# Four chained graph layers: rows turned by DMA in three stages, a stage's loads spread over its units, and its halves in two buffers

**Profiler page.** How to read it: one execution, slowest core, us unless ns; L and a number is a source line. 1 busy time by engine, 2 the same in 40 slices (tenths; PEclk the granted TensorE clock), 3 DMA queues, 4 the chain that set the end, 5 groups by cost and what they waited for, 6 DMA issues and landing times. The chain is left out here.

```text
span 2418.2 us, 36284 instructions
## 1 busy us (share of the span) xinstructions
PE 2243.0 (93%) x13898; PEld 1463.9 (61%) x13898; DVE 1617.1 (67%) x3125; ACT 987.7 (41%) x1699; POOL 52.2 (2%) x108
## 2 busy tenths in 40 slices
PE   5799989999998999999779999988999899999988
PEld 2344446655444555555445589978655799997645
DVE  7877555336457777789786587657543689994377
ACT  2533352322114333334322266556321567773231
POOL 0000000000000000000100000000000000000000
PEclk8899999999998999999989999999999999999999
DMA  2111153111007666563472055325421456661054
GB/s 90 46 46 68 47 156 112 49 37 65 18 1 197 157 150 167 126 168 88 163 154 49 24 198 182 120 89 179 105 42 33 166 208 233 234 210 52 26 132 113
DMA packets 240463, 271.96 MB, mean 112 GB/s; under 512 B 188887, under 2 KB 191451, under 8 KB 240170
## 3 DMA queue, kind: packets, MB, share of 16 engines
q1 hardware_dynamic: 234522, 243.01, 34.5%
q0 software_dynamic: 5776, 26.70, 3.6%
HBM read 202.72 MB, written 21.72 MB: 93 GB/s over the span
## 5 line engine op out<-in xcount | busy, mean ns | idle before, releaser
L841 ACT ACTIVATE room_logit<-room_logit,room_peak 128x1250 f32<-128x1250 f32 x200 | 268.4, 1342 | 337.5 <-DVE room_peak L915 336.4
L915 DVE CUSTOM_DVE_ANT_0 room_logit<-room_logit,room_logc 128x1250 f32<-128x1250 f32 x186 | 270.6, 1455 | 14.0 <-PEq L54 3.5
L781 PE MATMUL ps<-ident,room_logit 128*128 128x128 f32 x1430 | 192.3, 283 | 39.0 <-ACT room_logit L841 20.4
L904 DVE SCALAR_TENSOR_TENSOR room_logit<-room_s_row,room_d_most,room_s_row_fifth 128x1250 f32<-128x1250 f32 x134 | 203.2, 1516 | 11.2 <-PE ps L781 7.4
L781 PEld LDWEIGHTS ps<-ident,room_logit 128*128 128x128 f32 x1430 | 163.9, 145 | 55.0 <-ACT room_logit L841 25.6
L805 PE MATMUL ps<-feat,t3a_pt_hi 128*128 128x128 f32 x1600 | 194.0, 277 | 0.1
L805 PEld LDWEIGHTS ps<-feat,t3a_pt_hi 128*128 128x128 f32 x1600 | 187.3, 194 | 0.5 <-issue 0.3
L807 PE MATMUL ps<-slots,t1a_pt_hi 128*128 128x512 f16 x400 | 152.8, 382 | 2.9 <-DVE t1a_pt_lo L931 1.9
L808 PE MATMUL ps<-slots,t1a_pt_hi 128*128 128x512 f16 x400 | 152.6, 382 | 0.0
L809 PE MATMUL ps<-slots,t1a_pt_lo 128*128 128x512 f16 x400 | 152.6, 382 | 0.0
L805 PE MATMUL ps<-feat,t2a_pt_hi 128*128 128x192 f32 x800 | 138.0, 328 | 0.1
(11 more groups left out here) (390 smaller groups left out, 4989.6 us busy)
## 6 DMA issues: line engine op xcount, KB each, us to landing
room_logc<-logc_d SPq DMA_DIRECT2D x98, 640.0 KB, 4.0
room_logc<-bare_d SPq DMA_DIRECT2D x88, 640.0 KB, 4.1
slots<-in_L_gnn_W_dram SPq DMA_DIRECT2D x42, 256.0 KB, 3.0
room_s_row<-src_rows_d SPq DMA_DIRECT2D x14, 640.0 KB, 5.3
bare_d<-logs SPq DMA_DIRECT2D x10, 640.0 KB, 2.9
logc_d<-logs SPq DMA_DIRECT2D x10, 640.0 KB, 4.2
t2a_logc<-logc_d SPq DMA_DIRECT2D x10, 640.0 KB, 3.9
slots<-in_L_gnn_W_dram SPq DMA_DIRECT2D x12, 384.0 KB, 3.6
```

The source lines that it names most:

```text
L781: mm = pe.transpose(ps[:, k * P:(k + 1) * P], self.logit[:, u % 2, k * P:(k + 1) * P], ident[:])
L841: act.activation(self.logit[:, u % 2, 0:N], self.logit[:, u % 2, 0:N], ACT.Exp, bias=self.peak[:, u % 2:u % 2 + 1], scale=-1.0, accum_out= ...
L904: v.scalar_tensor_tensor(out=self.logit[:, u % 2, 0:N], in0=self.s_row[:, r, 0:N], scalar=self.d_most[:, h, i:i + 1], in1=self.fifth_rows[ ...
L915: v.tensor_tensor_reduce(self.logit[:, u % 2, 0:N], self.logit[:, u % 2, 0:N], self.logc[slot][:, 0:N], -1.0, -2 * NO_EDGE if self.loops e ...
```

**Old kernel.**

| what | value |
|---|---|
| time, median of 3 runs | 2418.13 us (2417.45 to 2425.31) |
| profiled execution, its own time | 2419.97 us |
| its span | 2418.2 us |
| mean granted TensorE clock | 0.973 |
| PE / DVE / ACT busy | 2243.0 / 1617.1 / 987.7 us |
| 100 to 300 us (counting): PE / DVE busy | 197.9 / 138.3 of 200 us, clock 1.00 |
| 1190 to 1250 us (`t1b`): PE / DVE busy, clock, DMA | 48.1 / 49.9 of 60 us, 0.91, 77% |
| 1250 to 1300 us: the same | 34.1 / 35.0 of 50 us, 0.83, 51% |
| 1300 to 1350 us: the same | 50.0 / 29.9 of 50 us, 0.97, 29% |
| 1350 to 1390 us: the same | 37.3 / 20.9 of 40 us, 1.00, 0% |
| 2170 to 2300 us (`l3b`): the same | 124.5 / 57.1 of 130 us, 0.99, 14% |
| `t1b` low half, issue to landing, min / median / max | 3.4 / 5.0 / 16.9 us |
| `t3b` low half, the same | 3.3 / 3.4 / 3.6 us |
| idle time at L807 in the stage of `t1a` | 2.9 us |

**Computes.**

```python
def gat_layer(x, W, att_src, att_dst, bias, src, dst, heads, out_ch):
    h = (x @ W).reshape(n, heads, out_ch)
    e = leaky_relu(a_src(h)[src] + a_dst(h)[dst], 0.2)
    alpha = softmax of e over the edges of each dst
    return segment_sum(alpha * h[src], dst) + bias

x = layernorm(x + block0(x))    # messages: softmax over edges, then two products
x = layernorm(x + block1(x))    # 4 heads of 512, elu, then 1 head of 768
x = layernorm(x + block2(x))    # layer_norm first; 4 heads of 192, then 2 of 96, then Wu
x = layernorm(x + block3(x))    # 8 heads of 128, relu, then 1 head of 768
```

**Modification.** Counts: the turn on TensorE and the copy out of PSUM (`keep`) become one transposing transfer of `count_h`. `Attention`: `p_hi` and `p_lo` have two buffers each, and their semaphores too. The stage of `t1b`: its ring of loaded log counts goes from 4 to 3; rows and weights are issued one unit at a time, each behind the landing of a low half; the weights are split in units 1 to 5; the normed rows are split in SBUF and turned by DMA. `upper(1)` moves from the end of one stage to the start of the next. `l3b`: its rows are split in SBUF and turned by DMA. `act_row`, `v_row` and `sp_row` were there before, for other projections.

```diff
 # counting
                         for i in range(T):
+                            sp.wait_ge(copied, i + 1)
+                            sp.dma_start_transpose(out=count_t[:, i], in_=count_h[:]).then_inc(count_in, 16)
                             sp.wait_ge(masked, i + 1)
...
-                        def turn(b):
-                            pe.wait_ge(copied, b + 1)
-                            if b:
-                                pe.wait_ge(count_in, b)
-                            for k in range(T):
-                                mm = pe.transpose(turned_ps[:, k * P:(k + 1) * P], count_h[:, k * P:(k + 1) * P],
-                                                  ident_h[:])
-                            mm.then_inc(turned, 1)
...
-                        def keep(b):
-                            act.wait_ge(turned, b + 1)
-                            act.activation(count_t[:, b].rearrange("p k s -> p (k s)"), turned_ps,
-                                           ACT.Copy).then_inc(count_in, 1)
 # Attention.highs (low is changed alike)
-                    if u > 1:
-                        act.wait_ge(self.split, NG + u - 1)
-                        act.wait_ge(self.hi_in, 16 * (u - 1))
-                    act.activation(self.p_hi[:], self.logit[:, u % 2], ACT.Copy).then_inc(self.high, 1)
+                    if u > 2:
+                        act.wait_ge(self.split, NG + u - 2)
+                        act.wait_ge(*self.half_in(self.hi_in, u - 2))
+                    act.activation(self.p_hi[:, u % 2], self.logit[:, u % 2], ACT.Copy).then_inc(self.high, 1)
 # the stage of t1b: SyncE
-                        for u in range(T):
-                            att.load_unit(sp, u)
-                            att.cross(sp, u)
-                        nxt.load_logs(sp)
+                        for u in range(T + BEHIND):
+                            if u < T:
+                                att.load_unit(sp, u)
+                                att.cross(sp, u)
+                            if u == T:
+                                nxt.load_logs(sp)
+                            if u >= BEHIND:
+                                lin.sp_row(sp, u - BEHIND)
 # GpSimd
-                        for u in range(2, max(T, lin.KT)):
-                            row_and_weights(u)
+                        for k in range(lin.KT):
+                            pool.wait_ge(*att.half_in(att.lo_in, max(k, 1)))
+                            lin.sp_weights(pool, ins["L2_gnn_W1"], k)
...
+                            row(k + 2)
+                        for u in range(lin.KT + 2, T):
+                            pool.wait_ge(*att.half_in(att.lo_in, u - 1))
+                            row(u)
 # TensorE
-                            turn_row(n, 0)
                             if n >= 1:
-                                lin.pe_products(pe, n - 1, [0])
-                                lin.pe_products(pe, n - 1, [1], between=lambda: turn_row(n, 1))
-                            else:
-                                turn_row(n, 1)
+                                lin.pe_products(pe, n - 1)
 # ScalarE
+                                act.wait_ge(staged, n + 1)
+                                if n:
+                                    act.wait_ge(lin.row_low, n)
+                                    act.wait_ge(*lin.row_in(lin.hi_in, n - 1))
+                                lin.act_row(act, n, stage[:, n % 2])
 # l3b: SyncE
+                            if u > LAST_HEAD:
+                                lin.sp_row(sp, u - LAST_HEAD - 1)
+                        lin.sp_row(sp, T - 1)
                         nxt.load_logs(sp)
 # l3b: TensorE
-                            turn_row(n - 1, 0)
                             products(n - 2, 0)
-                            if 0 <= n - 2 < T:
-                                lin.pe_products(pe, n - 2, [1], between=lambda: turn_row(n - 1, 1), at=lin.KT // 2)
-                            else:
-                                turn_row(n - 1, 1)
+                            products(n - 2, 1)
```

More of the change, by code:

```diff
@@ L137, in aggregate @@
                 over, msgs, exps, prods, his, los = sem("g_over"), sem("g_msgs"), sem("g_exps"), sem("g_prods"), sem("g_his"), sem("g_los")
-                copied, turned, count_in = sem("g_copied"), sem("g_turned"), sem("g_count_in")
+                copied, count_in = sem("g_copied"), sem("g_count_in")
                 summed, saved, logged_den = sem("g_summed"), sem("g_saved"), sem("g_logged_den")
                 guessed, chain, banded = sem("g_guessed"), sem("g_chain"), sem("g_banded")
-                N_CONST = 17
+                N_CONST = 16
                 TABLE = 16 + 2 * G
                 PEAK = 10
-                turned_ps = ps[:, 6 * BANK:6 * BANK + NP // 2].bitcast(F16)
                 with nc.Block() as block:
@@ L411, in _ @@
                         pe.matmul(bank(4, 1), ones[0:1, :], peak_row[:], start=True, stop=True).then_inc(peak_pe, 1)
-                        turn(0)
                         for b in range(1, T):
@@ L417, in _ @@
                             products(b - 1)
-                            turn(b)
                         products(T - 1)
@@ L429, in take @@
                             if b:
-                                act.wait_ge(turned, b)
+                                act.wait_ge(count_in, 16 * b)
                             act.activation(count_h[:], of, ACT.Copy).then_inc(copied, 1)
@@ L482, in _ @@
                             message(i)
-                        keep(0)
                         act.wait_ge(peak_step, PEAK)
@@ L495, in _ @@
                             save(b - 1)
-                            keep(b)
                             invert(b - 1)
@@ L717, in __init__ @@
                 self.inverted = sem(f"{name}_inverted")
-                self.hi_in, self.lo_in = sem(f"{name}_hi_in"), sem(f"{name}_lo_in")
+                self.hi_in, self.lo_in = ([sem(f"{name}_{half}_in{r}") for r in range(2)] for half in ("hi", "lo"))
                 self.semaphores = in_use[first:]
@@ L734, in enter @@
                 if self.crossed:
-                    self.p_hi = sb(ctx, f"{name}_p_hi", [P, NP], F16)
-                    self.p_lo = sb(ctx, f"{name}_p_lo", [P, NP], F16)
+                    self.p_hi = sb(ctx, f"{name}_p_hi", [P, 2, NP], F16)
+                    self.p_lo = sb(ctx, f"{name}_p_lo", [P, 2, NP], F16)
                 if self.scaled_rows:
@@ L743, in acc, with half_in @@
                 return bank(b, z - a)
+            def half_in(self, half, u):
+                return half[u % 2], 16 * ((u + 1) // 2)
             def logit_free(self, u):
@@ L799, in sums @@
                         elif c == 0 and g == 0:
-                            pe.wait_ge(self.hi_in, 16 * u)
-                            pe.wait_ge(self.lo_in, 16 * u)
+                            pe.wait_ge(*self.half_in(self.hi_in, u))
+                            pe.wait_ge(*self.half_in(self.lo_in, u))
                         for k in range(ka, kz):
@@ L923, in low @@
                     v.wait_ge(self.high, NG + u)
-                    if u > 1:
-                        v.wait_ge(self.lo_in, 16 * (u - 1))
-                    v.tensor_tensor(self.p_lo[:], self.logit[:, u % 2], self.p_hi[:], ALU.subtract
+                    if u > 2:
+                        v.wait_ge(*self.half_in(self.lo_in, u - 2))
+                    v.tensor_tensor(self.p_lo[:, u % 2], self.logit[:, u % 2], self.p_hi[:, u % 2], ALU.subtract
                                     ).then_inc(self.split, 1)
@@ L1961, in bass_gnn_kernel @@
         t1a = Attention(room, "t1a", H1, C1, scores1, logc_d, ins["L1_gnn_b1"], row_buffers=1, crossed=True)
-        t1b = Attention(room, "t1b", 1, D, scores2, logc_d, ins["L1_gnn_b2"], ring=4, after=t1a, crossed=True)
+        t1b = Attention(room, "t1b", 1, D, scores2, logc_d, ins["L1_gnn_b2"], after=t1a, crossed=True)
         def wide_attention_then_gat_in(att, nxt):
@@ L2271, in normed_attention_then_gat_in @@
                 banks = Banks("g5")
-                lin = Projection(ctx, "l2a", banks, D, H2 * C2, 2 * H2, heads=H2, natural=2)
+                y_hi = sb(ctx, "g5_y_hi", [P, D], F16)
+                stage = sb(ctx, "n2_stage", [P, 2, D], F32)
+                lin = Projection(ctx, "l2a", banks, D, H2 * C2, 2 * H2, heads=H2, natural=2, by_dma=D // P,
+                                 halves=lambda n: (y_hi[:], stage[:, n % 2].bitcast(F16)[:, 0:D]))
                 norm = RowNorm(ctx, "n1", x)
                 rows = sb(ctx, "n2_rows", [P, 2, D], F32)
-                stage = sb(ctx, "n2_stage", [P, 2, D], F32)
                 x_in = [sem(f"g5_x_in{i}") for i in range(T)]
@@ L2283, in next_rows, with weights_now @@
                     pe.wait_ge(att.acc_free, att.NC * T)
-                    pe.wait_ge(banks.x_taken, banks.x_uses)
                     nxt.turn_rows(pe)
+                def weights_now(u):
```

(75 more changed lines are left out.)

18 lines of the change are left out of this document (4 added, 14 removed).

**Outcome.** New time over old: 0.9833, so faster.

| | before | after |
|---|---|---|
| time, median | 2417.79 us (2415.6 to 2425.31, 4 runs) | 2377.83 us (2376.47 to 2380.47, 4 runs) |
| ratio, 95% interval | 1 | 0.9833 (0.9812 to 0.9853) |
| profiled execution: time, span | 2419.97, 2418.2 us | 2376.47, 2374.7 us |
| PE busy | 2243.0 us | 2215.2 us |
| mean granted clock | 0.973 | 0.974 |

The account below looks back on a forecast made before the run. TensorE was taken to set the pace at all three places where the change acts. The terms 8 + 26 + 16 = 50 us less, with 1 us taken off for contention, gave 2369 us, range 2352 to 2394.

Parts of the forecast that it names:

- The third block's second layer: Its row turns on TensorE (12.9 us, 4.5 us idle before) go to hidden transfers: about 16 us less.
- The counts: Counting: TensorE's turns of count rows (7.7 us busy, 2.1 us wait) go to hidden transfers: about 8 us less.
- 15 of the 21.4 us of waits for late low halves: Single-headed stage's start: of 21.4 us lost to three late low-half landings, 15 us come back.
- VectorE, then the limit, keeps 5: Single-headed stage, first six units: VectorE, busy 50 of 60 us, becomes the limit and keeps some 5 us.
- The whole stage: Single-headed stage: turns (10.3 us busy, 6.2 us idle) and late landings, less VectorE's share: net about 26 us less.
- the sum of 50 us: Whole kernel: counting 8, single-headed stage 26 and third block's second layer 16 us, together 50 us less.
- The change spreads the loads: Single-headed stage's start: late landings fall where transfers keep DMA engines 77% busy; spreading these goes with 15 us back.
- The double-buffered halves: Four-headed and last stages: should do little; 2.9 us idle at the former's products, the latter's transfers issued once halves are ready.
- The strongest way to the other side: Two projections: transfers queue, all twenty rows waited for by 5.0 us; adds 100 us, 2468 us; chance of slower 0.03.

**Why the prediction was right, and which of its sizes were off.**

The forecast was 2369 us; 2377.8 us were measured, 40.0 us less than before where 49 were forecast. **The main cause of the gain is that TensorE no longer turns the rows of two projections.** With TensorE turning them again in the third block's second layer alone, the kernel took 2392.7 us, 16.2 us more by its ratio to the kernel before; with that in the single-headed stage alone 2391.2 us, 14.3 us more; with the counts alone 2385.0 us, 3.9 us more. Together that is 34.4 of the 40.4 us that the ratio gives. Each of the three is known to some 6 us, so the rest isn't resolved. The other way round it is as clear: with rows and counts turned by the DMA, but with one buffer for each half and the loads and the splitting of weights as before, the kernel took 2384.3 us and kept 37.2 of the 40.4 us.

- *The third block's second layer gives 16 us, 12.9 us of transposes and most of 4.5 us of idle time before them.* It gave 16.2 us. TensorE was busy 124.5 of 130 us there, and the transfers took 3.2 us in the median with over 7 us of products per row before them: turning by DMA was hidden but for one wait of 2.0 us. That it came so near is not exact knowledge: the time is known to some 6 us, one pair of traces showed 17.8 us less for the stage, and over ten profiled kernels it is 14.3 us up to the last product. The products of this stage's attention alone took 356.5 to 363.5 us in eight kernels with the same code, so one pair of profiles can mislead by 7 us.
- *The counts give 8 us: 7.7 us of busy time and a wait of 2.1, rounded down.* This step was twice too large: 3.9 us by the timed ratio, 4.3 us by the traces of ten kernels, 3.7 us of it left at the end of the next layer. The busy time of ten short transposes was taken for what they cost; they hold up the next instruction by 0.55 us a tile, not 0.77, and the first tiles are turned while TensorE has time to spare, waiting for VectorE. And the wait for the copy of counts gave way to another of 1.6 us, for the saving of the products before.
- *In the single-headed stage, 15 of the 21.4 us of waits for late low halves come back, of which VectorE, then the limit, keeps 5.* The direction was right and the share of VectorE too small. In the two traces TensorE's waits for the low half fell by 16.8 us, but its waits for VectorE's freeing of the accumulators rose by 10.4 us, from 2.8 to 13.2. The idle stretch of 12.1 us before the sixth unit's products went, and one of 10.2 us came before the seventh unit's, at about the same time (up to 1267.1 and to 1268.6 us) and with another cause. The whole stage, with the transposes, was forecast at 26 us. It gave 24.6 us in the two traces; by time, what the other two places leave of 40.4 us is 20.3 us, and 5.7 us too much here with 4.1 us too much in the counts is what the sum of 50 us had too high. With TensorE turning the rows the stage took 218.9 us, without 208.2. And 1.6 us of the gain belong to no term of the forecast: from the last product of the four-headed stage to the first of this one it is 25.4 us before and 23.8 us in all nine kernels with the change in whole or in part. The first pass over the logits, which moved between the stages, and the shorter ring of log counts were never run alone.
- *The change spreads the loads, and that is why the halves land in time.* This reason wasn't needed. With the loads issued at once again the kernel took 2378.9 us, with one buffer for each half 2378.9 us, with both 2381.1 us, whose ratio to the kernel before (0.9831) is that of the changed kernel (0.9833). With loads and buffers as before, what removed the long landing is the splitting of the weights one unit later: it moves the moment at which the loading queue comes free and five loads of 384 KB are issued within 2.7 us. With that put back as well the kernel took 2384.3 us, one half landed after 16.3 us, and TensorE waited 12.8 us for it; in time that is 3.1 us above the changed kernel by ratio, within the intervals. That the spread loads would prevent the meeting under the old splitting wasn't tried. Nor do they keep every half in time: with spread loads and one buffer a half took 12.3 us beside two loads, though TensorE waited only 1.7 us for it.
- *The double-buffered halves do little in the other crossed stages.* So it was: from its first product with a turned tile to its last the four-headed stage took 423.3 us before, 423.1 after, and 424.2 with one buffer again; the last stage took 106.5 us before and 106.8 after.
- *The strongest way to the other side, all twenty rows waited for by 5.0 us.* It did not come: in the changed kernel TensorE stands idle at the first products with turned rows for 0.2 us in the single-headed stage and for 2.0 us in the eight-headed one, each once.

The new limit of the single-headed stage reads as a round trip between the engines, in which VectorE has most of the work; this is read from one trace and only in part tried. Its order stands in the timeline of the changed kernel, VectorE first, then ScalarE:

```profile
1258.47 0.67 DVE L1406 TENSOR_SCALAR x<-x,n_mean_var,n_root 128x768 f32<-128x768 f32 x1
1260.62 1.49 DVE L910 TENSOR_TENSOR t1b_p_lo<-room_logit,t1b_p_hi 128x1280 f16<-128x1280 f32 x1 [1.48 <-ACT t1b_p_hi L842]
...
1267.79 0.75 DVE L940 SCALAR_TENSOR_TENSOR x<-ps,t1b_inv,x 128x512 f32<-128x512 f32 x1
```

```profile
1258.58 0.84 ACT L1236 ACTIVATE g_y_hi<-n_stage 128x768 f16<-128x768 f32 x1 [7.75 <-DVE n_stage L2387]
1259.33 1.25 ACT L842 ACTIVATE t1b_p_hi<-room_logit 128x1280 f16<-128x1280 f32 x1
```

TensorE's products of a unit have one set of accumulators, which VectorE frees at L940. In its program that stands behind the next unit's low half and two passes over the logits. At 1258 us VectorE had just done two blocks of weights in one unit, which the moved splitting asks of it; ScalarE then took the new row's half before the attention's half (1258.58 before 1259.33), having waited 7.75 us for the row, and VectorE waited 1.48 us for ScalarE. From 1258 to 1268 us, while TensorE stood still, VectorE was busy for 8.2 of 10 us. With some 11 us of VectorE's work left out of these units the wait fell from 10.2 to 6.1 us, waits for the low half rose from 4.6 to 9.0 us, and the stage grew shorter by only 1.1 us in the trace; the timed ratio puts the whole kernel 5.8 us lower, inside the intervals. So leaving out that much didn't lift this limit. Whether another place for L940, a second set of accumulators or ScalarE's attention half first would, wasn't tried.

**What to carry to other kernels.**

Work that leaves the engine that sets the pace for a queue with time to spare can come back nearly in full: 14.3 and 16.2 us for moving 60 and 80 transposes with 16.5 and 17.4 us of busy and idle time. Where the transposes are short and back to back, count by how far they push the next instruction and not by their busy time: 7.7 us busy gave 3.9. A late transfer in a profile is first to be looked up in time beside the other queue's issues; a burst let loose by a semaphore can be moved away by the work that frees it, without touching the loads. That alone need not save time, as here, where it cost waits for VectorE. An idle stretch isn't a sum to collect: ask which engine would be ready next, as here 16.8 us fewer waits for the DMA came with 10.4 us more for VectorE.

**What the runs showed of the hardware.**

- Ten 128x128 float16 transposes in a row hold TensorE up for 0.55 us. Moved to the DMA, one such tile (128x1280) took 3.0 us from issue to landing (3.0 to 3.1 over ten), with the DMA engines 20% busy from 100 to 300 us, and nobody waited for it.
- A transposing transfer of 128x1280 lands in 3.3 to 3.6 us in the last stage of the kernel before, and in 16.9 and 16.3 us where five loads of 384 KB are issued on the other queue in the same 3 us. In another run one took 12.3 us behind two such loads, issued in the 1.5 us before it. Where the five loads were issued from 8.4 us before the next low half on, with none on its way, the longest landing of one was 5.7 us.
- An idle stretch costs clock behind it. From 1258 to 1268 us of the changed kernel TensorE was busy for 0.41 of 10 us. When it started again at 1268.6 us, its products of 512 columns came 0.43 us apart, and from 1271.5 us on 0.22 us apart; the granted clock was 0.55 from 1268.6 to 1271.7 us, near the lower of its two levels (1.2 of 2.4 GHz), and 1.00 from 1272 us on. Eight products took 3.1 us in place of 1.7, so the stretch of 10.2 us cost an estimated 1.4 us more.

```profile
1268.60 0.61 PE L791 MATMUL ps<-acc,t1b_pt_hi 128*128 128x512 f16 x1 [10.19 <-DVE x L940]
1269.00 0.63 PE L792 MATMUL ps<-acc,t1b_pt_hi 128*128 128x512 f16 x1
1269.43 0.63 PE L793 MATMUL ps<-acc,t1b_pt_lo 128*128 128x512 f16 x1
...
1271.47 0.38 PE L792 MATMUL ps<-acc,t1b_pt_hi 128*128 128x512 f16 x1
1271.69 0.38 PE L793 MATMUL ps<-acc,t1b_pt_lo 128*128 128x512 f16 x1
```
